# A four-layer image kernel: L1 folded into the spectral layer through linearity, layer norm and MLP re-ordered by tile, the last attention unit in a bank of its own, fillers taken out

## The chip, the cores and the metric

The kernel runs on all 8 cores of one Trainium2 chip. Each core takes one image of 16x16 tokens with 192 channels, and every core runs the same program on its own image; the cores do not exchange anything. The metric is the device time in microseconds of the slowest core. All data is float32.

## What is computed

Four layers follow one another, each adding to the residual x:

```
L0:  x = x + proj(window_attention(ln(x)));  x = x + gelu(ln(x) @ w1 + b1) @ w2 + b2
L1:  h = ln(x) @ W1 + b1;  h = h * sigmoid(1.702 * h);  x = x + (h @ W2 + b2)      # 12 hidden channels
L2:  X = rfft2(x);  o1 = relu(complex_mix(X, w1) + b1);  o2 = softshrink(complex_mix(o1, w2) + b2, 0.01)
     x = irfft2(o2) + x                                   # 8 blocks of 24 channels, 16 x 9 modes
L3:  as L0, with its own weights
```

The windows have 14x14 tokens, so that a 16x16 image gives one full window and three padded ones; there are 12 heads of 16 channels, and relative positions are added to the scores.

## The kernel before

The 256 tokens are two tiles of 128 partitions. Six streams are written out by hand, one for each engine, in `build` (L1154 to L1271): SP issues the DMAs, POOL fills constants and places border keys, PE multiplies, ACT and DVE share the work between. Semaphores are the only order between engines; each engine works strictly in its own order.

**Attention block** (`attention_block`, used for L0 and L3). `front_pe` (L445) transposes both normalised tiles, waits for both saved tiles, multiplies queries and keys with 256 columns at a time (L457), then the relative positions (L469) and values (L479). `front_act` (L891) saves the two transposed tiles (L266), loads the Exp table (L893, which goes through `load_table`, L202), copies queries and keys. The relative positions of L0 come by eight DMAs on SP's queue behind a zeroed tile, and behind these come the value weights, the key constants and the value bias along channels (L1168 to L1172), which POOL copies into the padded values (L398) and ACT needs before the border values (L920). Sixteen units of heads are then scored, exponentiated by ACT (L929), transposed by PE (L572) into the PSUM banks 4 and 6 in turn and saved to SBUF (L377) by ACT or DVE. Each bank is written again two units later, so `transposes` waits at L566 for the save of unit u-2. After the last unit come the corner outputs (L627), the inverse sums (L588, L811), the border and full outputs (L613, L598), the division (L818) and the projection (L636).

**Norm and MLP**. `mlp_dve` (L860) works tile by tile: tile 0 is added, normalised and saved while tile 1 is still on its way; its reciprocal root for tile 1 comes from POOL (L244). `mlp_pe` (L683) has the list STEPS: hidden blocks 0 and 1 are multiplied for tile 0 alone, then tile 1 is transposed and multiplied, and blocks 2 to 5 take both tiles (L705); the second products (L695) are interleaved. `mlp_act` (L946) loads the Gelu table before it saves the first tile.

**L1** (`bottleneck`, L975). Both tiles are normalised, transposed and saved; W1 is the stationary operand and the 12 hidden channels are the rows of the result (L1003); ACT takes the sigmoid (L1017), DVE gates (L1029), PE multiplies with W2 (L1008) and DVE adds to x (L1034). DVE has also added the bias b2 along channels (L1027).

**L2** (`fourier`, L1040). Once x holds L1's result, PE takes the spectrum (L1081), ACT saves it (L1109), two complex mixes run on PE (L1062 to L1065) for two halves of the channels, ACT adds each bias in evictions for the real and the imaginary part (L1113, L1119), DVE clips and subtracts (L1127, L1130), PE transposes (L1094), DVE saves (L1133), PE goes back to tokens (L1101) and DVE adds to x (L1138) and takes the moments for L3.

**Fillers**. `keep_warm(n, bank)` (L189) issues n products of a zero operand whose result nobody reads. Each fp32 product is two records in the trace.

Of the kernel before, what the change touches and what calls it, by code (L numbers as in the profile page):

```python
# [13 lines left out]
ACT = mybir.ActivationFunctionType  # L14
ALU = mybir.AluOpType
# [46 lines left out]
STEPS = [(0, (0,)), (1, (0,)), (0, (1,)), (1, (1,))] + [(f, (0, 1)) for f in range(2, FT)]  # L62
# [9 lines left out]
for _name, _n in (("ident", 128), ("vectors", 2 * len(VECTORS)), ("q_masks", 4), ("rel_masks", 2), ("L0_k_b", 2), ("L3_k_b", 2), ("L0_b1", FT), ("L3_b1", FT), ("L1_b1", 1),  # L72
                  ("L2_biases", 8)):
    START[_name] = (sum(n for _, n in START.values()), _n)
START_COLS = sum(n for _, n in START.values())

ALONG = ("L0_v_b", "L3_v_b", "L0_mlp_b2", "L1_b2", "L3_mlp_b2")
# [35 lines left out]
def build(nc, a, out):  # L113
    with ExitStack() as ctx:
# [167 lines left out]
        def attention_block(L, first, stored):  # L282
# [30 lines left out]
            N1 = Norm(L + "_ln1", 0 if first else 3, EPS[L], L + "_ln1_g", L + "_ln1_b", (0, 1, 2, 3))  # L313
            N2 = Norm(L + "_ln2", 1 if first else 4, EPS[L], L + "_ln2_g", L + "_ln2_b", (0, 1, 2, 3))
# [40 lines left out]
            PT = [ps[0:HALF, (4, 6)[u % 2], :] for u in range(UNITS)]  # L355
# [89 lines left out]
            def front_pe(pe):  # L445
                for t in range(TILES):
                    N1.transposes_pe(pe, t)
                keep_warm(2 if first else 3, REL_BANKS[1])
                N1.wait_saved(pe)
                pe.wait_ge(ones_set, 2)  # L450
                pe.wait_ge(q_loaded, 16 * len(q_loads))

                for bank, at, done in ((Q_BANKS[0], 0, q_product), (Q_BANKS[1], 128, q_product), (K_BANK, 256, k_product)):
                    if done is k_product:
                        pe.wait_ge(k_loaded, 16 * len(k_loads))
                    for k in range(2):
                        mm = nc.tensor.matmul(ps[:, bank, 0:TOK], w_qkv[0:CH + 1 - k, k, at:at + 128],  # L457
                                              xnT[0:CH + 1 - k, k, :], start=k == 0, stop=k == 1)
                    mm.then_inc(done, 1)
# [96 lines left out]
            def transposes(pe, u):  # L556
# [8 lines left out]
                if u >= 2:  # L565
                    pe.wait_ge(pt_saved[by_vector(u - 2)], saves(u - 2, by_vector(u - 2)))  # L566
# [116 lines left out]
            def mlp_pe(pe):  # L683
                pe.wait_ge(o_saved, OUTS)
                projection(pe, 0, 1).then_inc(proj_done, 1)
                pe.wait_ge(corner_saved, 2)
                projection(pe, 1, 1).then_inc(proj_done, 1)
                keep_warm(5, IDLE_BANKS[0])
                N2.transposes_pe(pe, 0)
                keep_warm(2, IDLE_BANKS[1])  # L690
                N2.wait_saved(pe, 0)
                pe.wait_ge(mlp_loaded, 16 * len(mlp_loads))

                def second_product(f, t):
                    return nc.tensor.matmul(ps[:, Y_BANKS[t], 0:C], hT[:, f, 128 * t:128 * t + 128], w2[:, f, :],  # L695
                                            start=f == 0, stop=f == FT - 1, skip_group_check=True)

                for step, (f, tiles) in enumerate(STEPS):
                    if step == 2:
                        N2.wait_saved(pe, 1)  # L700
                    if step >= 3:
                        pe.wait_ge(h_saved, step - 2)
                    n = 128 * len(tiles)
                    for k in range(2):
                        mm = nc.tensor.matmul(ps[:, H_BANKS[step % 3], 0:n], w1[:, k, 128 * f:128 * f + 128],  # L705
                                              xnT[0:CH, k, 128 * tiles[0]:128 * tiles[0] + n], start=k == 0, stop=k == 1)
                    mm.then_inc(h_product, 1)
                    if step == 1:
                        N2.transposes_pe(pe, 1)
                    if 2 <= step < len(STEPS) - 1:  # L710
                        pe.wait_ge(h_saved, step - 1)
                        for t in STEPS[step - 2][1]:
                            second_product(STEPS[step - 2][0], t)

                for t in range(TILES):
                    for f in range(FT - 3, FT):
                        pe.wait_ge(h_saved, f + len(STEPS) - FT + 1)
                        mm = second_product(f, t)
                    mm.then_inc(y_product, 1)
# [23 lines left out]
            def front_dve(dve):  # L743
                if first:
                    for t in range(TILES):
                        dve.wait_ge(x_loaded[t], 16)
                        N1.moments_dve(dve, t)
                for t in range(TILES):
                    N1.rstd_dve(dve, t)
                    N1.normalise_dve(dve, t)  # L750
                dve.wait_ge(start_loaded, 16)
                N1.save_dve(dve)
# [67 lines left out]

            def copy_corner_dve(dve):
# [11 lines left out]
            def attention_dve(dve):  # L833
# [22 lines left out]
                save_outputs_dve(dve, 1)  # L856
                dve.wait_ge(o_saved, 2)
                save_corner_dve(dve, slice(1, 2))

            def mlp_dve(dve, next_norm):  # L860
                def attention_added(t):
# [3 lines left out]

                attention_added(0)
                dve.wait_ge(attn_added, 1)
                N2.moments_dve(dve, 0)
                attention_added(1)
                N2.rstd_dve(dve, 0)  # L870
                N2.normalise_dve(dve, 0)
                dve.wait_ge(attn_added, 2)
                N2.moments_dve(dve, 1)
                N2.shifted_dve(dve, 1)
                N2.save_dve(dve, [0])
                N2.normalise_dve(dve, 1)
                N2.save_dve(dve, [1])
# [68 lines left out]
            def mlp_act(act):  # L946
                load_table(ACT.Gelu, 3 if first else 9)
                N2.save_act(act, [0])
                for step, (f, tiles) in enumerate(STEPS):
                    n = 128 * len(tiles)  # L950
                    act.wait_ge(h_product, step + 1)
                    nc.scalar.activation(hT[:, f, 128 * tiles[0]:128 * tiles[0] + n], ps[:, H_BANKS[step % 3], 0:n],  # L952
                                         ACT.Gelu, bias=b1[:, f:f + 1]).then_inc(h_saved, 1)
                    if step == 1:
                        N2.save_act(act, [1])
# [19 lines left out]
        def bottleneck():  # L975

            weights = sb("L1_weights", [CH, 2 * HID + C])
            w1 = weights[:, 0:2 * HID].rearrange("p (k n) -> p k n", k=2)
            w2 = weights[0:HID, 2 * HID:]
            b1, out_bias = constants("L1_b1", HID), along_channels("L1_b2")  # L980
            scaled_b1 = sb("L1_scaled_b1", [HID, 1])
            hid = sb("L1_hid", [HID, 2, TOK])
# [3 lines left out]
            scaled, h_product, sigmoid_done = sem("L1_bias_scaled"), sem("L1_h_product"), sem("L1_sigmoid_done")  # L986
            gated, biased = sem("L1_gated"), sem("L1_bias_added")
            y_product, y_added = sem("L1_y_product"), sem("L1_y_added")
            H_BANK, Y_BANKS, IDLE_BANK = 2, (0, 1), 3
# [5 lines left out]
            def pe_part(pe):  # L995
                keep_warm(7, IDLE_BANK)
                for t in range(TILES):
# [4 lines left out]
                for k in range(2):  # L1002
                    mm = nc.tensor.matmul(ps[0:HID, H_BANK, 0:TOK], w1[:, k, :], xnT[0:CH, k, :], start=k == 0, stop=k == 1)  # L1003
                mm.then_inc(h_product, 1)
                keep_warm(4, IDLE_BANK)
                pe.wait_ge(gated, 1)
                for t in range(TILES):
                    nc.tensor.matmul(ps[:, Y_BANKS[t], 0:C], hid[:, 1, 128 * t:128 * t + 128], w2,  # L1008
                                     start=True, stop=True).then_inc(y_product, 1)

            def act_part(act):
                nc.scalar.mul(scaled_b1[:, :], b1, SWISH).then_inc(scaled, 1)
                load_table(ACT.Sigmoid, 5)
                N.save_act(act)
                act.wait_ge(scaled, 1)
                act.wait_ge(h_product, 1)
                nc.scalar.activation(hid[:, 0, :], ps[0:HID, H_BANK, 0:TOK], ACT.Sigmoid, bias=scaled_b1[:, :], scale=SWISH  # L1017
                                     ).then_inc(sigmoid_done, 1)
                load_table(ACT.Sqrt, 6)

            def dve_part(dve):
# [3 lines left out]
                dve.wait_ge(along_loaded[1], 16)  # L1025
                for t in range(TILES):
                    nc.vector.tensor_tensor(x_res[:, t, :], x_res[:, t, :], out_bias, ALU.add).then_inc(biased, 1)  # L1027
                dve.wait_ge(sigmoid_done, 1)
                nc.vector.scalar_tensor_tensor(hid[:, 1, :], ps[0:HID, H_BANK, 0:TOK], b1, hid[:, 0, :],  # L1029
                                               ALU.add, ALU.mult).then_inc(gated, 1)  # L1030
                for t in range(TILES):
                    dve.wait_ge(y_product, t + 1)
                    dve.wait_ge(biased, t + 1)
                    nc.vector.tensor_tensor(x_res[:, t, :], x_res[:, t, :], ps[:, Y_BANKS[t], 0:C], ALU.add  # L1034
                                            ).then_inc(y_added, 1)
# [314 lines left out]
```

## Time and profile before

| what | value |
|---|---|
| three timed runs | 124.49, 124.98, 125.02 us; median 124.98 us |
| the profiled execution's own time | 124.08 us |
| its span, first to last instruction | 122.3 us on the slowest core (core 7); 122.0 to 122.3 us on all |
| busy, core 7 | PE 113.3 us, ACT 75.6, DVE 66.5, POOL 39.6 |
| mean granted TensorE clock | 1.000 on six cores, 0.998 on two |

The span is 1.8 us shorter than the execution's own time; that part lies before the first and behind the last instruction. Record times are from the start of the span. A PE row that says "x12" with a time covers the stretch from the first start to the last end.

### The profile page before, as it was taken

How to read it: one execution, taken by the hardware profiler on the slowest of the kernel's cores; microseconds unless marked ns; L12 is line 12 of the kernel's file. 1: busy time of each engine (PE TensorE's matmuls, PEld its weight loads, DVE VectorE, ACT ScalarE, POOL GpSimd, SP SyncE). 2: the span in 40 equal slices, each digit the busy share in tenths (PEclk: the TensorE clock that was granted, in tenths of full speed). 3: DMA queues.
4: the chain of work that ended last, by engine and by line, in shares of the span. 5: the costliest groups of instructions: out<-in, count | busy, mean ns of one | idle time of the engine just before them, and what ended most of it. 6: DMA issues, size and time to landing. Idle time of an engine off the chain costs nothing.

```text
span 122.3 us, 3392 instructions; the slowest of 8 cores (122.0 to 122.3 us)
## 1 busy us (share of the span) xinstructions
PE 113.3 (93%) x1320; PEld 92.7 (76%) x1320; DVE 66.5 (54%) x180; ACT 75.6 (62%) x238; POOL 39.6 (32%) x105
## 2 busy tenths in 40 slices
PE   6999999899999689998999999999999999968991
PEld 6977997575768579894778998898766576857980
DVE  5655377789764730078403482527878885563011
ACT  4187299999775644443546018829999976575330
POOL 8699705034510187038400003550105251010000
PEclk9999999999999999999999999999999999999999
DMA  3627789200068921279000000000000000000001
GB/s 93 114 43 125 169 160 217 79 5 0 10 113 145 255 78 22 41 169 279 10 0 0 5 0 0 0 5 0 3 0 5 0 5 3 5 0 0 0 0 64
DMA packets 6691, 6.80 MB, mean 56 GB/s; under 512 B 722, under 2 KB 5970, under 8 KB 6676
## 3 DMA queue, kind: packets, MB, share of 16 engines
q1 hardware_dynamic: 6532, 6.49, 23.9%
q8 instruction: 10, 0.16, 0.5%
q10 hardware_dynamic: 144, 0.10, 0.3%
q14 instruction: 5, 0.04, 0.1%
HBM read 6.39 MB, written 0.20 MB: 54 GB/s over the span
## 4 chain that ended last, share of the span: by engine, by line
PE 57%; ACT 17%; SPq 6%; DVE 6%; DMA 6%; issue 3%; POOL 2%; ACTq 0%; POOLq 0%
PE ps L705 9%; ACT probs L929 8%; PE ps L572 7%; SPq L197 6%; PE ps L695 6%; DMA vectors_along_channels<-in_along 6%; PE ps L192 5%; PE ps L598 4%; PE ps L535 4%; PE ps L457 2%; PE ps L552 2%; ACT L202 2%; PE ps L636 2%; PE ps L1101 2%; PE ps L1081 2%
## 5 line engine op out<-in xcount | busy, mean ns | idle before, releaser
L929 ACT ACTIVATE probs<-ps,neg_max 112x196 f32<-112x196 f32 (+1 forms) x64 | 26.7, 454 | 0.5 <-DVE neg_max L768 0.5
L192 PE MATMUL ps<-idle_operand 128*128 128x128 f32 x122 | 18.7, 304 | 1.0 <-DVE idle_operand L1260 1.0
L768 DVE TENSOR_REDUCE neg_max<-ps 112x2 f32<-112x392 f32 (+1 forms) x32 | 16.7, 560 | 4.6 <-PE ps L535 3.3
L192 PEld LDWEIGHTS ps<-idle_operand 128*128 128x128 f32 x122 | 17.2, 217 | 1.7 <-DVE idle_operand L1260 1.0
L572 PE MATMUL ps<-constants_and_vectors,probs 112*98 112x112 f32 (+1 forms) x128 | 17.0, 268 | 0.5 <-ACT probsT L377 0.5
L572 PEld LDWEIGHTS ps<-constants_and_vectors,probs 112*98 112x98 f32 (+1 forms) x128 | 12.1, 127 | 5.1 <-issue 3.5
L929 ACT ACTIVATION_READ_ACCUMULATOR probs<-ps,neg_max 112x1 f32 (+1 forms) x64 | 15.1, 236 | 0.0
L705 PE MATMUL ps<-xnT,L_w 96*128 96x128 f32 (+1 forms) x64 | 13.1, 332 | 1.9 <-ACT xnT L266 1.9
L952 ACT ACTIVATE hT<-ps,constants_and_vectors 128x128 f32<-128x128 f32 (+1 forms) x16 | 6.7, 421 | 10.8 <-PE ps L705 10.6
L705 PEld LDWEIGHTS ps<-xnT,L_w 96*128 96x128 f32 x64 | 10.0, 190 | 3.2 <-ACT xnT L266 2.8
L202 ACT ACT_TABLE_LOAD x9 | 11.5, 1283 | 1.3 <-PEq L1341 1.2
L377 DVE COPY probsT<-ps 98x448 f32<-98x448 f32 (+1 forms) x16 | 9.9, 632 | 1.4 <-PE ps L572 1.4
L535 PE MATMUL ps<-k_pair,q_pair 64*112 64x196 f32 x96 | 10.5, 344 | 0.0
L695 PE MATMUL ps<-L_w,hT 128*128 128x192 f32 x48 | 10.1, 330 | 0.0
L884 DVE TENSOR_TENSOR x_res<-x_res,ps 128x192 f32<-128x192 f32 x4 | 1.4, 355 | 15.4 <-PE ps L695 15.4
L377 ACT COPY probsT<-ps 98x448 f32<-98x448 f32 (+1 forms) x16 | 8.8, 559 | 1.4 <-PE ps L572 1.3
L535 PEld LDWEIGHTS ps<-k_pair,q_pair 64*112 64x112 f32 x96 | 7.4, 172 | 2.4 <-issue 1.5
L773 POOL TENSOR_SCALAR probs<-probs,border_inv 128x196 f32<-128x196 f32 x8 | 7.2, 902 | 6.3 <-DVE border_inv L778 6.0
L695 PEld LDWEIGHTS ps<-L_w,hT 128*128 128x128 f32 x48 | 8.1, 190 | 0.8 <-ACT hT L952 0.4
L244 POOL TENSOR_TENSOR L_ln_rstd<-L_ln_std,exponent 128x1 f32<-128x1 f32 x4 | 2.3, 580 | 18.6 <-DVE L_ln_std L239 18.6
L389 POOL COPY k_pair<-constants_and_vectors 32x1176 f32<-32x1176 f32 (+1 forms) x8 | 7.3, 918 | 2.0 <-DVE x_n L249 1.7
L732 DVE SCALAR_TENSOR_TENSOR q_pair<-ps,constants_and_vectors,q_pair 128x256 f32<-128x256 f32 x12 | 5.2, 478 | 4.4 <-PE ps L506 4.4
(114 smaller groups left out, 185.1 us busy)
## 6 DMA issues: line engine op xcount, KB each, us to landing
L_w<-in_L_conv_mlp_w SPq DMA_DIRECT2D x4, 576.0 KB, 7.7
k_pair<-in_key_onehot SPq DMA_DIRECT2D x6, 98.0 KB, 3.5
L_rel_pos<-in_L_rel_pos SPq DMA_DIRECT2D x16, 24.5 KB, 2.4
L_w_qkv<-in_L_qkv SPq DMA_DIRECT2D x2, 192.0 KB
L_w_proj<-in_L_proj SPq DMA_DIRECT2D x2, 192.0 KB, 5.0
vectors_along_channels<-in_along SPq DMA_DIRECT2D x1, 384.0 KB, 6.1
L_w_qkv<-in_L_qkv SPq DMA_DIRECT2D x2, 144.0 KB, 2.6
dft<-in_dft SPq DMA_DIRECT2D x1, 288.0 KB, 8.0
```

The source lines that it names most:

```text
L192: nc.tensor.matmul(ps[:, bank, 0:128], idle[:, :], idle[:, :], start=True, stop=True)
L197: queue.dma_start(dst, src).then_inc(done, 16)
L202: nc.scalar.activation(unused[:, n:n + 1], epsilon[:, 0:1], function)
L377: copy(probsT[:, u, 0:cols], PT[u][:, 0:cols]).then_inc(pt_saved[by_vector(u)], 1)
L389: nc.gpsimd.tensor_copy(k_pair[rows, slots, 1:WINDOWS, :].rearrange("c s w k -> c s (w k)"), k_bias[rows, 0:n].rearrange("c (s o) -> c s o ...
L535: mm = nc.tensor.matmul(S[bank][0:QHALF, t, :], q_pair[rows, par, slot, QHALF * t:QHALF * t + QHALF], k_pair[rows, slot, 0, :], start=True ...
L572: mm = nc.tensor.transpose(PT[u][:, at:at + q], probs[0:q, u % RING, t, HALF * k:HALF * k + HALF], start[0:q, 0:q])
L695: return nc.tensor.matmul(ps[:, Y_BANKS[t], 0:C], hT[:, f, 128 * t:128 * t + 128], w2[:, f, :], start=f == 0, stop=f == FT - 1, skip_group ...
L705: mm = nc.tensor.matmul(ps[:, H_BANKS[step % 3], 0:n], w1[:, k, 128 * f:128 * f + 128], xnT[0:CH, k, 128 * tiles[0]:128 * tiles[0] + n], s ...
L768: nc.vector.tensor_reduce(neg_max[0:rows, u % RING, :], S[s_bank(u)][0:rows, :, :], AXX, ALU.max, negate=True).then_inc(max_done, 1)
L773: op(probs[:, u % RING, t, :], probs[:, u % RING, t, :], border_inv[:, u % RING, t:t + 1], None, ALU.mult).then_inc(border_ready[t], 1)
L929: ex = nc.scalar.activation(probs[0:rows, u % RING, t, :], S[s_bank(u)][0:rows, t, :], ACT.Exp, bias=neg_max[0:rows, u % RING, t:t + 1], a ...
```

## The change

- **Norm before attention**: `front_pe` transposes tile 0, issues two fillers, multiplies tile 0's queries, transposes tile 1, multiplies tile 0's keys and then all of tile 1, in products of 128 columns. In L3 tile 0 is normalised before tile 1's image is added. `front_act` takes the standard deviations itself; in L0 it saves both tiles before the Exp table, in L3 it loads the table between them.
- **One of L0's eight relative-position DMAs** goes to ACT's queue, ahead of its standard deviations.
- **Last unit**: its transposed probabilities go to bank 2, and it waits for no save.
- **Last division** is made in two halves of 128 tokens.
- **MLP**: both tiles are normalised, transposed and saved before the first product; six equal steps of 256 columns; 7 fillers in place of 5; both standard deviations from ACT with DVE's reciprocal; the Gelu table behind the saves.
- **L1 and L2**: the spectrum of x without L1's result is taken while L1's norm runs. The hidden activations have tokens in rows, with a 13th column of ones for b2. Their spectrum (13 rows) times W2 is added to the spectrum in PSUM, and W2 times the transposed activations is added to the image in PSUM; x itself is not updated by L1. Biases of both mixes are a 97th row of the weights against a row of ones (real part) and zeros (imaginary part) in the spectra, set by four POOL memsets. ACT takes one Relu for both parts; the second mix is read by DVE directly from PSUM.
- **Fillers**: all 13 of L1 and all 9 of L2 go; the 9 ahead of L3 become 3, and its next 3 become 2.

```diff
-            PT = [ps[0:HALF, (4, 6)[u % 2], :] for u in range(UNITS)]
+            PT = [ps[0:HALF, (4, 6)[u % 2] if u < UNITS - 1 else 2, :] for u in range(UNITS)]
...
             def front_pe(pe):
-                for t in range(TILES):
-                    N1.transposes_pe(pe, t)
-                keep_warm(2 if first else 3, REL_BANKS[1])
-                N1.wait_saved(pe)
+                N1.transposes_pe(pe, 0)
+                keep_warm(2, REL_BANKS[1])
+                N1.wait_saved(pe, 0)
...
+                for t in range(TILES):
+                    for n, (bank, at, done) in enumerate(products):
+                        if n == 2:
+                            pe.wait_ge(k_loaded, 16 * len(k_loads))
+                            if t == 0:
+                                N1.transposes_pe(pe, 1)
+                        tokens = slice(128 * t, 128 * t + 128)
...
+                    if t == 0:
+                        N1.wait_saved(pe, 1)
...
-                if u >= 2:
+                if 2 <= u < UNITS - 1:
                     pe.wait_ge(pt_saved[by_vector(u - 2)], saves(u - 2, by_vector(u - 2)))
...
-                keep_warm(5, IDLE_BANKS[0])
-                N2.transposes_pe(pe, 0)
+                keep_warm(7, IDLE_BANKS[0])
+                for t in range(TILES):
+                    N2.transposes_pe(pe, t)
                 keep_warm(2, IDLE_BANKS[1])
-                N2.wait_saved(pe, 0)
+                N2.wait_saved(pe)
...
+                for f in range(FT):
+                    if f >= 3:
+                        pe.wait_ge(h_saved, f - 2)
                     for k in range(2):
+                        mm = nc.tensor.matmul(ps[:, H_BANKS[f % 3], 0:TOK], w1[:, k, 128 * f:128 * f + 128],
+                                              xnT[0:CH, k, :], start=k == 0, stop=k == 1)
...
             def front_act(act):
-                N1.save_act(act)
-                load_table(ACT.Exp, 1 if first else 7)
+                N1.std_act(act, 0)
+                if first:
+                    N1.std_act(act, 1)
+                act.wait_ge(start_loaded, 16)
+                N1.save_act(act, [0])
+                if first:
+                    N1.save_act(act, [1])
+                    load_table(ACT.Exp, 1)
+                else:
+                    N1.std_act(act, 1)
+                    load_table(ACT.Exp, 7)
+                    N1.save_act(act, [1])
...
             def mlp_act(act):
+                N2.save_act(act)
                 load_table(ACT.Gelu, 3 if first else 9)
...
-            def pe_part(pe):
-                keep_warm(7, IDLE_BANK)
-                for t in range(TILES):
-                    N.transposes_pe(pe, t)
-                keep_warm(2, IDLE_BANK)
+            def pe_part(pe, spectrum_of_x, dft):
+                spectrum_of_x(pe, 0)
+                spectrum_of_x(pe, 1, [0])
+                N.transposes_pe(pe, 0)
+                spectrum_of_x(pe, 1, [1])
+                N.transposes_pe(pe, 1)
                 N.wait_saved(pe)
                 pe.wait_ge(loaded, 16 * len(loads))
-                for k in range(2):
-                    mm = nc.tensor.matmul(ps[0:HID, H_BANK, 0:TOK], w1[:, k, :], xnT[0:CH, k, :], start=k == 0, stop=k == 1)
+                for t in range(TILES):
+                    for k in range(2):
+                        mm = nc.tensor.matmul(hidden[:, t, :], xnT[0:CH + 1 - k, k, 128 * t:128 * t + 128],
+                                              w1[0:CH + 1 - k, k, :], start=k == 0, stop=k == 1, skip_group_check=True)
                 mm.then_inc(h_product, 1)
-                keep_warm(4, IDLE_BANK)
                 pe.wait_ge(gated, 1)
                 for t in range(TILES):
-                    nc.tensor.matmul(ps[:, Y_BANKS[t], 0:C], hid[:, 1, 128 * t:128 * t + 128], w2,
-                                     start=True, stop=True).then_inc(y_product, 1)
+                    mm = nc.tensor.matmul(ps[0:HID + 1, G_BANK, 0:2 * MODES], hid[:, t, :], dft[:, t, :],
+                                          start=t == 0, stop=t == TILES - 1)
+                mm.then_inc(g_product, 1)
+                for t in range(TILES):
+                    mm = nc.tensor.transpose(ps[0:HID + 1, HT_BANK, 128 * t:128 * t + 128], hid[:, t, :], ident)
+                mm.then_inc(hid_turned, 1)
...
+            def add_to_spectrum(pe, c, dst):
+                pe.wait_ge(g_saved, 1)
+                return nc.tensor.matmul(dst, w2[:, c * CH:(c + 1) * CH], hid_spec[:, :], start=False, stop=True,
+                                        skip_group_check=True)
+
+            def add_to_image(pe, t, dst):
+                pe.wait_ge(hidT_saved, 1)
+                return nc.tensor.matmul(dst, hidT[:, 128 * t:128 * t + 128], w2, start=True, stop=False,
+                                        skip_group_check=True)
...
-                    dve.wait_ge(r2, 2 * c + 2)
-                    nc.vector.tensor_scalar(clip[:, c, :], spec2[:, c, :], -SHRINK, SHRINK, ALU.max, ALU.min
+                    dve.wait_ge(m2, c + 1)
+                    nc.vector.tensor_scalar(clip[:, c, :], ps[0:CH, M2_BANKS[c], 0:2 * MODES], -SHRINK, SHRINK, ALU.max, ALU.min
...
-                load(A0, "rel")
+                waits.append((A0["rel"][1], 16 * len(A0["rel"][0])))
+                issue(sp, A0["rel"][0][:7], A0["rel"][1])
...
-                keep_warm(9, 5)
+                keep_warm(3, 5)
...
+                act.wait_ge(A0["rel_pos_zeroed"], 2)
+                issue(act, A0["rel"][0][7:], A0["rel"][1])
```

## Rows read from the trace of the kernel before

**Rows 1.** The page: busy time, and the chain that ended last by engine.
```profile
PE 113.3 (93%) x1320; PEld 92.7 (76%) x1320; DVE 66.5 (54%) x180; ACT 75.6 (62%) x238; POOL 39.6 (32%) x105
...
PE 57%; ACT 17%; SPq 6%; DVE 6%; DMA 6%; issue 3%; POOL 2%; ACTq 0%; POOLq 0%
```

**Rows 2.** The chain in order of time: start us, us, what; L0.
```profile
11.87 6.96 DMA vectors_along_channels<-in_along
...
20.24 0.31 ACT v_win L920
...
34.88 0.51 ACT probsT L377
...
35.53 0.56 PE ps L572 x4
...
47.25 0.33 PE ps L695 x2
```

**Rows 3.** The timeline (start us, us, engine, line), L0's front.
```profile
1.04 4.98 PE L192 MATMUL ps<-idle_operand 128*128 128x128 f32 x22 [1.04 <-DVE idle_operand L1260]
...
6.34 0.80 ACT L266 ACTIVATE xnT<-ps,constants_and_vectors 96x128 f32<-96x128 f32 x2 [1.68 <-PE ps L259]
...
7.16 1.28 ACT L202 ACT_TABLE_LOAD   x1
...
8.57 0.35 ACT L896 COPY qT<-ps 128x256 f32<-128x256 f32 x1
...
10.14 1.54 PEld L469 LDWEIGHTS ps<-L_rel_pos,qT 128*32 128x32 f32 x64 [0.48 <-DMA L_rel_pos<-in_L_rel_pos]
```

**Rows 4.** The timeline, L0's attention end, norm and MLP.
```profile
34.70 0.37 PEld L572 LDWEIGHTS ps<-constants_and_vectors,probs 112*98 112x98 f32 x4 [0.19 <-issue]
...
39.41 0.35 DVE L863 TENSOR_TENSOR x_res<-x_res,ps 128x192 f32<-128x192 f32 x1 [0.53 <-PE ps L636]
...
42.62 0.82 PE L705 MATMUL ps<-xnT,L_w 96*128 96x128 f32 x5 [0.38 <-ACT xnT L266]
...
44.59 0.70 PE L705 MATMUL ps<-xnT,L_w 96*128 96x128 f32 x4 [0.59 <-ACT xnT L266]
...
52.35 0.35 DVE L884 TENSOR_TENSOR x_res<-x_res,ps 128x192 f32<-128x192 f32 x1 [7.37 <-PE ps L695]
```

**Rows 5.** The timeline, L1 and L2.
```profile
56.72 1.03 PE L1003 MATMUL ps<-xnT,L_weights 96*12 96x256 f32 x4
...
58.87 0.91 PE L1008 MATMUL ps<-L_weights,L_hid 12*128 12x192 f32 x4
...
60.23 2.18 PE L1081 MATMUL ps<-dft,x_res 128*96 128x288 f32 x8
61.54 0.40 ACT L1109 COPY spectrum<-ps 96x288 f32<-96x288 f32 x1 [1.71 <-PE ps L1081]
...
65.38 0.64 ACT L1119 ACTIVATE mixed<-ps,constants_and_vectors 96x144 f32<-96x144 f32 x2 [0.33 <-PE ps L1065]
```

**Rows 6.** The timeline, the end of L2 and L3's front.
```profile
68.89 2.22 PE L1101 MATMUL ps<-spectrum_T,idft 96*128 96x192 f32 x12
...
70.94 2.17 PE L192 MATMUL ps<-idle_operand 128*128 128x128 f32 x18
...
77.04 1.74 PE L469 MATMUL ps<-L_rel_pos,qT 128*32 128x112 f32 x64
```

**Rows 7.** The groups by line and shape.
```profile
L1133 DVE COPY spectrum_T<-ps 96x288 f32<-96x288 f32 x2 | 0.9, 450 | 0.2 <-PE ps L1094 0.2
...
L1127 DVE TENSOR_SCALAR clipped<-mixed 96x288 f32<-96x288 f32 x2 | 0.6, 306 | 6.1 <-ACT mixed L1119 6.1
...
L1017 ACT ACTIVATE L_hid<-ps,L_scaled_b 12x256 f32<-12x256 f32 x1 | 0.5, 466 | 1.2 <-PE ps L1003 1.2
```

**Rows 8.** Stretches: PE, PEld, DVE, ACT, POOL busy, granted clock, DMA, GB/s.
```profile
55.00:58.00 3.00, 2.50 (x14) 1.39 (x15) 2.48 (x5) 1.06 (x3) 2.46 (x3) 1.00 0.99 286
121.00:122.00 1.00, 0.00 (x0) 0.00 (x0) 0.00 (x0) 0.00 (x0) 0.00 (x0) 0.93 0.30 98
```

More of the change, by code:

```diff
@@ L946, in mlp_act @@
             def mlp_act(act):
+                N2.save_act(act)
                 load_table(ACT.Gelu, 3 if first else 9)
[L948 to L955, printed above, removed]
+                for f in range(FT):
+                    act.wait_ge(h_product, f + 1)
+                    nc.scalar.activation(hT[:, f, :], ps[:, H_BANKS[f % 3], 0:TOK], ACT.Gelu, bias=b1[:, f:f + 1]
+                                         ).then_inc(h_saved, 1)
             def store_sp(sp):
@@ L1011, in act_part @@
+                mm.then_inc(g_product, 1)
+                for t in range(TILES):
+                    mm = nc.tensor.transpose(ps[0:HID + 1, HT_BANK, 128 * t:128 * t + 128], hid[:, t, :], ident)
+                mm.then_inc(hid_turned, 1)
             def act_part(act):
-                nc.scalar.mul(scaled_b1[:, :], b1, SWISH).then_inc(scaled, 1)
                 load_table(ACT.Sigmoid, 5)
                 N.save_act(act)
-                act.wait_ge(scaled, 1)
                 act.wait_ge(h_product, 1)
-                nc.scalar.activation(hid[:, 0, :], ps[0:HID, H_BANK, 0:TOK], ACT.Sigmoid, bias=scaled_b1[:, :], scale=SWISH
-                                     ).then_inc(sigmoid_done, 1)
+                nc.scalar.activation(gate[:, :, :], hidden, ACT.Sigmoid, scale=SWISH).then_inc(sigmoid_done, 1)
@@ L1031, in dve_part @@
[L1031 to L1035, printed above, removed]
+                nc.vector.tensor_tensor(hid[:, :, 0:HID], hidden, gate[:, :, :], ALU.mult).then_inc(gated, 1)
+                dve.wait_ge(g_product, 1)
+                nc.vector.tensor_copy(hid_spec[:, :], ps[0:HID + 1, G_BANK, 0:2 * MODES]).then_inc(g_saved, 1)
@@ L1066, in mix, with bias_rows_pool @@
                                         skip_group_check=True)
+            def bias_rows_pool(pool):
+                for n, tile in enumerate((spec, spec1)):
+                    for part in range(2):
+                        if n or part:
+                            pool.wait_ge(rows_set, 2 * n + part)
+                        nc.gpsimd.memset(tile[CH:CH + 1, :, part * MODES:(part + 1) * MODES], 1.0 - part
+                                         ).then_inc(rows_set, 1)
             def negate_pool(pool):
@@ L1325, in layout @@
             blocks[b, :, n, :, :, b, :] = w[:, b].transpose(1, 0, 3, 2)
[L1326 to L1327 removed]
+    shared["L2_weights"] = np.concatenate([blocks.reshape(CH, 4, 2 * CH), biases.reshape(1, 4, 2 * CH)])
     a["vectors"] = np.concatenate([pairs(columns[n]) for n in VECTORS], 1)
```

214 lines of the change are left out of this document (105 added, 109 removed).

## The prediction

> **What bounds the kernel now.** I read the page first: PE is busy for 93% of the span and 57% of the chain that ended last is PE's [rows 1]. That share hides what matters here, because fillers and products that wait in line count as busy. So I went to the chain in order of time and then to the timeline of each stage that the diff touches. In L0 the chain runs down SP's DMA queue to the load of the value bias (issued 11.87, landed 18.83), through POOL to ACT's border values at 20.24 [rows 2]; ACT's own exponentials reach that point only 0.16 us earlier (the timeline names 0.16 us of idle there). From there it is a relay of ACT, PE and DVE. At the attention's end ACT saves unit 13 until 35.39 and only then PE may turn unit 15 at 35.53 [rows 2]. L1 and L2 are almost serial: each product waits for an eviction. The reader should look there for latencies, not for busy shares.
>
> **Prices used.** A 128-column record of an fp32 product follows the next after 0.112 us at full clock: 18 fillers ahead of L3 span 2.17 us, less 0.27 for the last, over 17 steps [rows 6]. A product is two records: 0.22 for 128 columns, 0.33 for 192 [rows 2], 0.43 for 256 (1.03 less 0.38 over 3 steps is 0.217 a record, [rows 5]), 0.50 for 288 (2.18 less 0.42 over 7, [rows 5]). Where a price in the steps below has no row of its own it is the length of the same instruction elsewhere in the timeline.
>
> **1. L0's front.** Before, tile 0's and 1's saves end at 7.14, the Exp table is loaded at 7.16 and the first query copy starts at 8.57, so a table costs 1.41 us on ACT; the relative products start at 10.14 [rows 3]. Now PE multiplies tile 0 from about 6.84 (6.34 + 0.45 for one save) for 8 x 0.112 = 0.90, turns tile 1, seen by ACT 0.48 later at 8.22; its save ends at 8.69, the table lets ACT go at 10.10, and two copies of 0.35 end at 10.79. The relative products start at 10.83, 0.69 later than before, though the DMA they waited for comes 0.58 earlier (one issue of 0.58 less on SP). That earlier queue also brings the bias 0.6 us sooner, so it no longer binds; ACT does, 0.69 - 0.16 = **+0.53**. ACT's DMA issue of 0.4 to 0.6 us starts when the zeroing ends at 3.39 and can put off the standard deviation from 3.91 to 4.0; PE is still in its fillers until 5.7, so it costs nothing. POOL's four memsets of one row lie in its wait before the key fill (4.28 to 5.47) and cost nothing, or some tenths of POOL time whose first user, the values at 11.8, has over 1 us to spare. The bounds: 0 if the table or the turn overlaps better, +0.9 if the slowest core is one whose clock rises late.
>
> The Trainium skill (ScalarE: Activation LUTs, What ACT_TABLE_LOAD costs) puts a switch of tables at 1.28 us plus a drain of 1.38. By that rule the moved table would cost some 1.25 us more here and the sum would be -1.4. The trace disagrees, since the next copy starts 1.41 us after the load began [rows 3], so this gets no chance below.
>
> **2. The last unit's bank, twice.** PE has turned unit 14 from 34.70 in 0.37 [rows 4] and unit 15's exponential ends at 34.88, so unit 15 can go at 35.09 in place of 35.53: **-0.44** in L0 and the same in L3. The corner products behind it need unit 13's save, done at 35.39, before 35.58: late enough. Bounds: 0 and -0.5.
>
> **3. Norm and MLP, twice.** From the first residual add (39.41, [rows 4]) DVE now does both tiles' adds and moments (to 41.21), the second standard deviation (0.30) ends at 41.55, and tile 1 is normalised at 42.38. Its transpose is seen 0.54 later, a save takes 0.45, and the first product starts at 43.40, against 42.62 before [rows 4]: +0.78. The Gelu table now lies behind the saves and ends at 44.8; the hidden product of block 0 is there at 44.4, but PE needs the result only after three blocks, at 46.0: nothing. Then PE runs six hidden blocks of two 0.43 products, 6 x 0.86, six second products of 0.33, and tile 0's last three (0.98) with 0.38 to the reader, 8.5 us to DVE's add, plus 0.05 for the last Gelu: 51.92 in place of 52.35 [rows 4]. The old order lost 0.6 us before 44.59 waiting for tile 1 [rows 4] and some tenths in its half steps. Together **-0.43** in each of L0 and L3; bounds +0.3 (half of the latencies of the norm missed) and -0.8. The split division gains nothing, because PE is in the first projections until 0.1 us after the save.
>
> **4. L1.** The spectrum of x is four products of 0.50. They lie where fillers lay, between the last second product and tile 1's transposes, and move nothing. The new hidden products have 12 moving columns but reload 128 columns eight times: 8 x 0.11 = 0.88, like the old 4 x 0.215. No gain there. The sigmoid has 24 columns for 256; between nothing and its old 0.466 [rows 7] I take 0.22, since ACT's 128x1 forms take 0.20, and likewise 0.20 for DVE's gate, old 0.47: the product behind it starts at 58.35 in place of 58.87 [rows 5]. Then come a spectrum of 4 records (0.97 + 0.34 to its reader, as 60.23 to 61.54 shows for four), a DVE copy of 0.45, two records and 0.34: ACT's spectrum copy at 61.00, not 61.54 [rows 5]: **-0.54**. Bounds -0.2 and -0.9.
>
> **5. L2.** The mixes stay 0.97 each. ACT's pair of evictions after mix 2 (0.65 with the gap to DVE 0.68, [rows 5]) goes; DVE's clip reads PSUM, for which the nearest row is the 96x288 copy at 0.450 in place of 0.306 [rows 7], +0.15 for each half. PE's two image products (0.65) sit in DVE's shadow except for some 0.4 us before the first transposes, which DVE's second half covers. Going through: mix 2's second half seen at 65.58, DVE 0.45 + 0.48, transposes seen 0.5 later, a copy of 0.45: the back product starts at 67.60, not 68.89 [rows 6]. After L1's 0.54 this is **-0.75**. Bounds -0.4 and -1.0.
>
> **6. L3's front.** From the back product to the relative products it was 77.04 - 68.89 = 8.15 us. Now DVE's and ACT's single steps lead to tile 0's saves at 72.2, PE 0.90, tile 1 turned and saved (0.48 + 0.47), 0.90, a copy: 7.96. **-0.19**; bounds +0.5 and -0.6. The Exp table (1.41) is done at about 73.6, just when tile 1's transpose arrives.
>
> **Sum.** 0.53 - 0.44 - 0.43 - 0.54 - 0.75 - 0.19 - 0.44 - 0.43 = -2.7 us. The profiled execution (124.08, span 122.3) becomes 121.4 with a span of 119.6. The median of the runs shown is 124.98, 0.9 above that execution, and I carry the same difference: **122.3 us**.
>
> **Rivals.**
> *The clock falls without fillers (0.27).* Place: between tile 1's transposes in L1 (55.9) and the hidden spectrum (58.35) PE has nothing but tiny products, then gaps of 0.6 and 0.3 us. There the kernel before had six fillers, and the clock was 1.00 [rows 8]. For it: the clock is granted by what PE did before. The first 22 records of the kernel took 4.98 us [rows 3], 0.224 a record, twice the 0.112 of later, so they ran at 1.2 GHz, and core 7's clock falls inside 121.0 to 122.0 [rows 8], 2 us after its last product. Against it: PE is never wholly idle for over 0.8 us, and five of eight cores show no fall in the 2 us at the end. Price: the hidden spectrum (0.97), its products (0.97) and four mixes (3.9) are 5.8 us of products on the path, and each runs twice as long for as long as the clock is low: +2.5 if it is low for half of them, +5 for nearly all. The point of decision is 2.7 us of such products. Result 124.8 to 127.3, that is, no change or slower. The Trainium skill (TensorE: Matmul & The Clock Gate, Part 1) says that the slow state is the default and activity releases it; by that rule this rival is the one to fear, and the two ends of the trace agree with it.
>
> *The norms eat it (0.13).* If steps 1, 3 and 6 go by their bad bounds (+0.9, +0.3 twice, +0.5), what is left is 2.0 - 0.88 - 1.29 = -0.2: 124.8 us. For it: the staggered order before was made of fewer waits per tile; against: each term follows row by row.
>
> *L0's front costs nothing (0.10):* the bias load, not ACT, was the bound, and a DMA queue that starts 0.6 us sooner lets everything behind it move: 121.4 us.
>
> **Chances.** The forecast has 0.50, the clock 0.27, the norms 0.13, the free front 0.10. About 0.5% (0.6 us) is what a measurement of this kernel can tell from no change. Of the clock's share two thirds are slower, of the norms' most is the same; the forecast and the free front are faster: faster 0.69, same 0.13, slower 0.18. The range 121.1 to 125.6 takes in the free front and the small end of the clock's price.
>
> **What would show it.** Right: L0's first exponential about 0.7 us later; PE's unit 15 directly behind unit 14; the first L705 0.8 us later after the first residual add but an even run of 256-column steps; spectrum copy 0.5 us nearer to L1's norm; no ACT between mix 2 and the clip; clock 1.00 in L1 and L2. Wrong: a clock near 0.5 in any core's L1 or L2, mixes of 2 us in place of 0.97, or L0's exponentials no later than before.

## The result and the profile after

The changed kernel takes 134.68 us (median of 4 runs, 133.58 to 136.41) where the kernel before takes 125.0. The ratio is 1.0749, 95% interval 1.0649 to 1.085: slower by 7.5%. Some executions of these kernels show a lower granted clock on one die and take longer; ratios and intervals leave them out, medians and ranges do not. The forecast was 122.3 with a range up to 125.6. Both the sign and the range are wrong.

The page of the changed kernel's profiled execution (133.58 us, span 131.8 on core 3; all cores 128.4 to 131.8). First comes busy time, then the granted clock and the DMA share in 40 slices of 3.3 us, then the chain by engine.

```profile
PE 118.4 (90%) x1292; PEld 94.8 (72%) x1292; DVE 65.6 (50%) x181; ACT 73.0 (55%) x229; POOL 39.9 (30%) x107
...
PEclk9999999999999999998555595999999999999999
DMA  4649792000460001629600000000000000000001
...
PE 58%; DMA 16%; ACT 14%; DVE 4%; POOL 2%; issue 2%; SPq 1%; ACTq 0%
```

Two things are new against [rows 1]. DMA holds 16% of the chain where it held 6%, and the clock row has five slices at 5. Busy shares say nothing of either: PE is busy for 90% against 93%. The chain in order of time shows one piece that no step of the prediction had:

```profile
34.78 21.54 DMA L_weights<-in_L_weights
56.40 1.17 POOL L_weights L1111
57.57 1.16 POOL v_win L397 x4
58.73 0.54 POOL L_ln_rstd L243
...
61.40 1.75 PE ps L1028 x8
...
66.37 2.20 PE ps L1061 x4
...
78.08 3.68 PE ps L1146 x12
...
87.22 1.74 PE ps L475 x64
```

L2's weights are issued at 34.78 and land at 56.32, after 21.5 us. POOL waits for them to negate a block (L1111), and behind that instruction in POOL's order lie the value-bias copies and L1's reciprocal roots. In the kernel before, the same load landed 10.0 us after its issue, and POOL did not wait for it. The line of that load among the DMA issues (KB, us to landing), then SP's and POOL's lines of the timeline:

```profile
L_weights<-in_L_weights SPq DMA_DIRECT2D x1, 288.0 KB, 10.0
...
34.43 3.32 SPq L197 DMA_DIRECT2D L_w_qkv<-in_L_qkv  x4
...
45.84 1.17 POOL L1070 TENSOR_SCALAR L_weights<-L_weights 96x384 f32<-96x384 f32 x1
```

The timeline of the changed kernel (start us, us, engine, line) shows SP's queue and the start of L1:

```profile
33.12 0.38 SPq L196 DMA_DIRECT2D L_weights<-in_L_weights  x1
...
34.78 2.39 SPq L196 DMA_DIRECT2D L_weights<-in_L_weights  x1
37.21 15.88 SPq L196 DMA_DIRECT2D L_w_qkv<-in_L_qkv  x4
...
52.10 0.35 DVE L897 TENSOR_TENSOR x_res<-x_res,ps 128x192 f32<-128x192 f32 x1 [8.17 <-PE ps L703]
...
56.37 1.70 PE L1119 MATMUL ps<-dft,x_res 128*96 128x288 f32 x6 [3.32 <-DMA L_weights<-in_L_weights]
56.40 1.17 POOL L1111 TENSOR_SCALAR L_weights<-L_weights 97x384 f32<-97x384 f32 x1 [11.11 <-DMA L_weights<-in_L_weights]
...
59.30 0.90 DVE L248 TENSOR_SCALAR x_n<-x_res,L_ln_moments,L_ln_rstd 128x192 f32<-128x192 f32 x2 [4.96 <-POOL L_ln_rstd L243]
```

Layer 0 ends on time: the last add is at 52.10 (52.35 before, [rows 4]). Then DVE waits 4.96 us for a reciprocal root. PE waits for the load as well, 3.32 us ahead of the first six records of the spectrum of x, but it is through with them at 58.07, before DVE has its root. Stretches of the same core (length in us; PE, PEld, DVE, ACT, POOL busy; granted clock, DMA share, GB/s):

```profile
46.00:48.00 2.00, 2.00 (x12) 1.87 (x11) 0.00 (x0) 0.57 (x3) 0.00 (x0) 1.00 0.07 22
...
61.60:75.30 13.70, 13.10 (x39) 8.18 (x39) 1.70 (x5) 3.28 (x7) 2.38 (x3) 0.50 0.23 56
...
78.70:82.10 3.40, 3.40 (x13) 3.40 (x13) 1.74 (x6) 0.30 (x1) 0.00 (x0) 0.50 0.00 0
```

The first line is a core whose DMA engines are busy for 0.07, about one in sixteen (0.0625), and move 22 GB/s. The other two are the clock at its lower level, 1.2 GHz, for 13.7 and again 3.4 us. All eight cores fall: cores 0, 2 and 5 for 13.7 us, the others for 17.1 in all. So there are two suspects, a load and the clock, and in the changed kernel they come together.

### The profile page after: what moved, and what is told of

Read it like the earlier page. It is cut to its first block, busy times and chain, and to the rows that moved or that the text cites. A ratio compares the mean times of both kernels' runs of the same rounds, so it can differ in the third digit from the quotient of the medians.

```text
span 131.8 us, 3339 instructions; the slowest of 8 cores (128.4 to 131.8 us)
## 1 busy us (share of the span) xinstructions
PE 118.4 (90%) x1292; PEld 94.8 (72%) x1292; DVE 65.6 (50%) x181; ACT 73.0 (55%) x229; POOL 39.9 (30%) x107
## 4 chain that ended last, share of the span: by engine, by line
PE 58%; DMA 16%; ACT 14%; DVE 4%; POOL 2%; issue 2%; SPq 1%; ACTq 0%
DMA L_weights<-in_L_weights 16%; ACT probs L952 8%; PE ps L578 7%; PE ps L191 5%; PE ps L710 4%; PE ps L541 4%; PE ps L604 3%; PE ps L703 3%; PE ps L1094 3%; PE ps L1146 3%; PE ps L512 3%; PE ps L475 3%; PE ps L485 2%; PE ps L558 2%; PE ps L459 2%; ACT L201 2%
## 5 line engine op out<-in xcount | busy, mean ns | idle before, releaser
L191 PE MATMUL ps<-idle_operand 128*128 128x128 f32 x72 | 12.4, 332 | 1.0 <-DVE idle_operand L1301 1.0
L191 PEld LDWEIGHTS ps<-idle_operand 128*128 128x128 f32 x72 | 11.9, 248 | 1.1 <-DVE idle_operand L1301 1.0
L265 ACT ACTIVATE xnT<-ps,constants_and_vectors 96x128 f32<-96x128 f32 x10 | 4.5, 455 | 14.1 <-PE ps L258 14.1
L201 ACT ACT_TABLE_LOAD x9 | 11.5, 1283 | 1.3 <-PEq L1385 1.2
L710 PE MATMUL ps<-xnT,L_w 96*128 96x256 f32 x48 | 11.9, 383 | 0.2
L710 PEld LDWEIGHTS ps<-xnT,L_w 96*128 96x128 f32 x48 | 8.8, 189 | 1.4 <-ACT xnT L265 0.6
L974 ACT ACTIVATE hT<-ps,constants_and_vectors 128x256 f32<-128x256 f32 x12 | 5.7, 473 | 7.4 <-PE ps L710 7.4
L229 ACT ACTIVATE L_ln_std<-L_ln_moments,epsilon 128x1 f32<-128x1 f32 x8 | 2.3, 295 | 13.5 <-DVE L_ln_moments L224 13.5
L703 PE MATMUL ps<-L_w,hT 128*128 128x192 f32 x48 | 9.5, 330 | 0.0
L406 POOL COPY x_win<-xnT 96x56 f32<-96x56 f32 (+2 forms) x8 | 2.0, 281 | 21.5 <-ACT xnT L265 21.5
```

The source lines that it names most:

```text
L191: nc.tensor.matmul(ps[:, bank, 0:128], idle[:, :], idle[:, :], start=True, stop=True)
L201: nc.scalar.activation(unused[:, n:n + 1], epsilon[:, 0:1], function)
L265: nc.scalar.activation(xnT[0:CH, 0, 128 * t:128 * t + 128], self.turned(t, 0), ACT.Identity, scale=vector(self.gain, 0), bias=vector(self. ...
L710: mm = nc.tensor.matmul(ps[:, H_BANKS[f % 3], 0:TOK], w1[:, k, 128 * f:128 * f + 128], xnT[0:CH, k, :], start=k == 0, stop=k == 1)
L974: nc.scalar.activation(hT[:, f, :], ps[:, H_BANKS[f % 3], 0:TOK], ACT.Gelu, bias=b1[:, f:f + 1]).then_inc(h_saved, 1)
```

## Experiments

Line numbers differ by a few from kernel to kernel. "The nine fillers" are those of the first diff below.

**Undo each suspect, and both.** `split` loads each 97-row weight tensor as 96 rows and 1 row; `split_fill` adds nine fillers in L1 and L2; `fill` adds the fillers alone; `before_nofill` takes the 22 fillers of L1 and L2 out of the kernel before.

```diff
+loads = [(weights[0:CH, :], a["L1_weights"][0:CH]), (weights[CH:CH + 1, :], a["L1_weights"][CH:CH + 1])]
...                                # split: L2's weights alike
+keep_warm(2, 5)                   # ahead of N.wait_saved in L1
+keep_warm(3, 5)                   # ahead of pe.wait_ge(gated, 1)
+keep_warm(2, 1)                   # behind hid_turned
+keep_warm(2, 5)                   # ahead of pe.wait_ge(sT, 2), the back product
```

> The changed kernel, with its two loads of 97 rows (weights of L1, weights of L2) each issued as one load of 96 rows and one of the last row. Theory W (the 97-row load lands late, 21.5 us after its issue, PE stands still for 3.3 us ahead of L1, POOL's chain is 4.4 us late, and only this idle time takes the clock down): the load lands in about 10 us as before, the clock stays at 1.00 in L1 and L2 and the time is 122.3 us. Theory C (the missing fillers take the clock down whatever the loads do): the load lands early too, but the clock falls in L1 all the same, and the time is 125 to 130 us.

> As split, and with nine fillers (2 ahead of the wait for the saved tiles, 3 ahead of the gate, 2 behind the turned hidden activations, 2 ahead of the back product). Both theories: about 122.3 us, clock 1.00 throughout. If it is well above 123, a step of the predicted sum is wrong besides.

> The changed kernel with the same nine fillers and the 97-row loads as they are. Theory W: the fillers stand behind the wait for the load, so PE is idle before them and the clock falls all the same: 128 us or more. Theory C: the fillers hold the clock, and only the wait of 4.4 us is left: 126 to 127 us.

> The kernel before without its 13 fillers in L1 and its 9 in L2, nothing else changed. Theory C: the clock falls to 0.50 in L1 or L2 in most cores and the time is 127 us or more. Theory W: the gaps of at most 1 us do not matter, the clock stays at 1.00 and the time is 124.5 to 125.2, the before's own.

| kernel | median us | ratio to before, 95% | mean clock by core |
|---|---|---|---|
| changed kernel | 134.68 | 1.0749 [1.0649, 1.085] | 0.934 to 0.948 |
| fill | 130.25 | 1.038 [1.0329, 1.0431] | 0.960 to 0.986 |
| split | 127.17 | 1.0113 [1.0073, 1.0153] | 0.945 to 0.972 |
| split_fill | 122.39 | 0.977 [0.9729, 0.981] | 1.000 |
| before_nofill | 130.85 | 1.0419 [1.0367, 1.0472] | 0.934 to 0.960 |

Each suspect stands alone. The load is early again in `split` (POOL negates at 44.5 to 45.3 in all cores), and still the clock falls in every core, so it does not need the late load. One stretch of `split`, core 2, same columns:

```profile
58.00:65.00 7.00, 6.85 (x17) 3.33 (x18) 0.86 (x3) 2.23 (x5) 1.31 (x2) 0.53 0.00 1
```

Without fillers the clock costs 127.17 - 122.39 = 4.8 us; the slow load, with fillers, costs 130.25 - 122.39 = 7.9 us, part of which is again clock. The part can be told: in the executions of `fill` at 129.81 and 129.92 us two cores each kept the clock at 1.000, with spans of 124.5 to 125.3, against a median span of 119.6 in `split_fill`. So the load by itself costs 4.9 to 5.7 us of span, and the rest comes with the clock of the cores that fall. Together they cost 12.3 us. The kernel before loses 5.6 us when its fillers go, so the clock's price does not hang on the rest of the change. One stretch of `before_nofill`, core 2, same columns:

```profile
60.00:65.00 5.00, 4.18 (x10) 2.72 (x11) 0.94 (x3) 1.46 (x3) 0.79 (x2) 0.50 0.07 22
```

With fillers the slow load alone still puts POOL at the head of the chain (`fill`, in order of time):

```profile
34.79 21.95 DMA L_weights<-in_L_weights
56.82 1.17 POOL L_weights L1114
```

**Why is the load slow?** 97 rows against 96 leaves two readings: any tensor over 96 rows is slow, or 97 in particular. `rows98` is the changed kernel with the nine fillers and both tensors padded to 98 rows, one load each. `before_97rows` is the kernel before with one row of padding in L2's weights and nothing else.

```diff
+fw = sb("L2_weights", [CH + 2, 2, 2, 3, CH])      # rows98; L1_weights alike
+fw = sb("L2_weights", [CH + 1, 2, 2, 3, CH])      # before_97rows
```

> The changed kernel with the nine fillers; both weight tensors have a 98th row of zeros that nothing uses, and each is loaded whole in one load of 98 rows. Theory D (the load is slow because 97 rows have no divisor by which they can be spread over the 16 DMA engines): 98 = 14 x 7 spreads over many engines, the load lands in about 10 us and the time is that of split_fill, 122.4 us. Rival (any load of more than 96 rows, or of a count that is no multiple of 16, is slow): the load still lands about 21 us after its issue and the time is about 130 us, that of fill.

> The kernel before, with all its fillers; only the weights of L2 get a 97th row of zeros that nothing uses and are loaded in one load of 97 rows. Theory W: it lands at about 55 us; PE needs it at 60, but POOL waits for it with the negation, and the reciprocal roots of L1's norm stand behind that and the value fill, so L1's norm is about 4 us late, PE is idle over 3 us with the seven fillers used up, and the clock falls: 129 us or more. If only the wait counts: 128.5 to 129.5 us with the clock at 1.00. Rival (the load matters only to the changed order of PE, where it stands ahead of L1): 125.2 us.

`rows98` takes 122.11 us (ratio 0.9717, 0.9653 to 0.9781), clock 1.000. Its SP queue in the timeline, and two of its stretches (columns as above):

```profile
34.57 0.93 SPq L196 DMA_DIRECT2D L_weights<-in_L_weights  x1
35.55 2.45 SPq L196 DMA_DIRECT2D L_w_qkv<-in_L_qkv  x4
```
```profile
38.00:40.00 2.00, 2.00 (x22) 1.69 (x15) 0.97 (x4) 1.24 (x2) 0.00 (x0) 1.00 1.01 226
40.00:42.00 2.00, 1.54 (x14) 1.35 (x13) 1.82 (x9) 0.59 (x2) 0.00 (x0) 1.00 0.95 183
```

With 3 KB more in L2's tensor the core's DMA engines are busy and move 226 GB/s, all loads under way together, where the changed kernel's line of 46 to 48 us shows 22, and 2.45 us of SP for the next four loads in place of 15.88. POOL's negation starts at 45.2. The 373 KB of the two 97-row loads at 22 to 23 GB/s are some 16 to 17 us, an estimate, which is most of the 21.5. The Trainium skill (DMA: Bandwidth & Descriptors, Why a DMA increments its semaphore by 16 and not by 1) says that a transfer from SP's queue runs on the largest number of engines, up to 16, that divides its row count: 16 for 96 rows, 14 for 98, one for 97. The share of 0.07 agrees with one engine. For 98 rows the share of 1.01 shows only that it is no longer one: other loads run at the same time, and no run here tells 14 engines from 16.

In `before_97rows` POOL's negation starts at 51.3 to 52.0 in six cores and at 54.0 and 54.6 in two (45.8 before). From its chain and SP's queue, core 1:

```profile
34.70 19.27 DMA L_weights<-in_L_weights
54.05 1.18 POOL L_weights L1070
```
```profile
34.70 0.72 SPq L197 DMA_DIRECT2D L_weights<-in_L_weights  x1
35.46 15.51 SPq L197 DMA_DIRECT2D L_w_qkv<-in_L_qkv  x4
```

Six cores have spans of 121.8 to 122.4, as before; the two late ones 126.5 and 129.0, with clocks 0.987 and 0.960. The median is 129.2 (125.22 to 130.75, 4 runs); there is no interval for it, and in the run at 125.22 no core lost time (spans 121.8 to 123.4), so the price in time is seen in single cores only. One useless row reproduces the slow load in all eight cores, and it also shows the cliff: a negation at 52 costs nothing, one at 54 costs 4 us or more, clock included.

**Which of the two 97-row loads?** `l2_split_only` has the nine fillers and splits L2's weights alone; L1's 82 KB (the expectation has 65) stay at 97 rows.

```diff
+(fw[0:CH, :, :, 0:2, :], a["L2_weights"][0:CH]), (fw[CH:CH + 1, :, :, 0:2, :], a["L2_weights"][CH:CH + 1])
```

> As the changed kernel with the nine fillers and only L2's weights loaded as 96 rows and 1 row; L1's weights (65 KB) stay one load of 97 rows. Theory (what hurts is how long L2's large 97-row load keeps the engines and SP's queue, 21.5 us): this kernel is as fast as the one with both loads split, 122.4 us within 0.5 us, POOL's negation of L2's weights before 46 us, clock 1.00. Rival (every 97-row load hurts, also a small one): L1's load lands over 5 us late and keeps the later loads back, so the time lies between 122.8 and 126.

It takes 122.2 us (0.977, 0.9711 to 0.9829), clock 1.000 on all cores, and POOL negates at 44.6 to 46.4: L1's load is harmless for the time, the large one is the cause.

**Are all nine fillers needed?** `fill_l1_only` is `split_fill` without the two ahead of the back product.

```diff
-keep_warm(2, 5)
 pe.wait_ge(sT, 2)
```

> As split_fill without the two fillers ahead of L2's back product; the seven of L1 stay. Theory (the clock is lost in L1 alone, where the tiny hidden products stand): 122.4 us, clock 1.00. Rival (L2's end needs its own): the clock falls near 68 to 72 in some cores and the time is 123.5 us or more.

It takes 123.53 us (0.9807, 0.9708 to 0.9907). In the profiled execution four cores stay at clock 1.000 with spans of 119.5 to 120.1, and four fall to 0.986 with 121.0 to 121.4. Core 6, timeline and stretch:

```profile
67.62 3.90 PE L1151 MATMUL ps<-spectrum_T,idft 96*128 96x192 f32 x12 [0.65 <-DVE spectrum_T L1174]
```
```profile
68.00:72.00 4.00, 4.00 (x18) 4.00 (x18) 1.70 (x6) 0.29 (x1) 0.00 (x0) 0.60 0.00 0
```

The twelve back products take 3.90 us in place of 2.22 [rows 6]. The fall costs each of the four cores some 1.4 us of span. In time the two fillers are worth about 1.1 us, by the ratio of 0.9717 of `rows98` in the same comparison, but the intervals overlap.

**The size of the bank term.** `old_last_bank` is `split_fill` with the last unit back in bank 6 behind unit 13's save.

```diff
+PT = [ps[0:HALF, (4, 6)[u % 2], :] for u in range(UNITS)]
+if u >= 2:
```

> As the changed kernel with both loads split and nine fillers, but the last attention unit's probabilities go to bank 6 again and wait for unit 13's save, in L0 and L3. Theory (the own bank saves 0.44 us in each layer, as forecast): 0.9 us over 122.4, so 123.3, ratio 0.984. Rival (L3's attention was as long in the changed kernel as before, so the bank gains in L0 alone or nothing): 122.4 to 122.8, ratio 0.977 to 0.980.

It takes 122.81 us (0.9828, 0.9779 to 0.9876) beside 122.2 for `l2_split_only` in the same comparison: 0.6 us for both layers, with intervals that overlap. The spans agree: their median over cores and executions is 120.7 against 119.9. The traces are sharper. The chain of `old_last_bank` in both layers:

```profile
35.91 0.51 ACT probsT L376
36.55 0.56 PE ps L578 x4
37.11 0.61 PE ps L633 x43
...
100.86 0.51 ACT probsT L376
101.50 0.56 PE ps L578 x4
102.06 0.61 PE ps L633 x41
```

From L0's corner products to L3's it is 64.95 us here and 64.54 in `split_fill` (36.43 to 100.97), so in L3 the bank is worth 0.41, close to the 0.44 of step 2.

**The Exp table in L0.** `early_exp` is `split_fill` and `best` is `rows98`, each with the table loaded between the two saves of L0.

```diff
 N1.save_act(act, [0])
 if first:
-    N1.save_act(act, [1])
     load_table(ACT.Exp, 1)
+    N1.save_act(act, [1])
```

> As split_fill, but L0's Exp table is loaded between the saves of tile 0 and tile 1 in place of behind both. Theory (step 1 of the prediction: the table behind the second save puts off L0's queries by the 1.4 us that it takes, and ACT passes on what lies beyond the arrival of the bias): ACT is free between 7.1 and 8.5, so the relative products start about 0.9 us sooner and the time falls by 0.7 to 1.0 us against split_fill, to about 121.5. Rival (L0's front is bound by PE or the DMAs): no change, 122.4.

> As the changed kernel with the nine fillers, both weight tensors padded to 98 rows, and L0's Exp table loaded between the two saves. Theory (the parts add up): 0.4 to 0.9 us under the 122.1 of 98 rows alone, so 121.2 to 121.7, ratio 0.969 to 0.973, L0's border values at about 20.6. Rival (L0's front then waits for the bias load or the second save): 122.0 to 122.3, ratio 0.974 or more.

`early_exp` takes 121.97 us (0.9721, 0.9646 to 0.9795) beside 122.11 for `rows98` in the same comparison; `best` takes 122.09 (0.9764, 0.9715 to 0.9814) beside 122.2 for `l2_split_only`. The forecast gains, 0.7 to 1.0 us for the first and 0.4 to 0.9 for the second, are not there. In the timeline of `best` the first exponential comes 0.29 earlier than `split_fill`'s 17.79:

```profile
7.11 1.28 ACT L201 ACT_TABLE_LOAD   x1
...
10.79 1.74 PE L475 MATMUL ps<-L_rel_pos,qT 128*32 128x112 f32 x64
...
17.50 0.42 ACT L952 ACTIVATE probs<-ps,neg_max 112x196 f32<-112x196 f32 x1 [0.26 <-DVE neg_max L780]
18.10 1.20 POOL L397 COPY v_win<-vectors_along_channels 98x192 f32<-98x192 f32 x4 [2.68 <-DMA vectors_along_channels<-in_along]
```

POOL's bias copies then end at 19.3, ahead of ACT, so nothing else binds here. But 0.3 us is too small for these intervals: a gain of that size is neither shown nor excluded. The version to keep is `rows98` or `l2_split_only`, 2.3 to 2.8% faster than before.

## Why the prediction was wrong

The step that failed is one that was never made: steps 4 and 5 take the weights of L1 and L2 as landed in time, and so put the change of their loads at nothing without a reason. Of the added bias row the text priced four POOL memsets and the mixes ("stay 0.97 each"); it did not price the loads that grew from 96 to 97 rows. Their issue stands on SP's queue in L0's attention, far from the stages that the sum walked through, and L2's load had over 6 us of slack before. Grown by a row, it took 21.5 us in place of 10.0 and cost 4.9 us before L1's hidden products. The code itself held the hint: the projection weights (`w_qkv`) also have 97 rows and are loaded as 96 and 1. The range could not cover it, because no bound and no rival had a load in it.

The second failure is the weight of a rival, not its mechanism. "The clock falls without fillers" had 0.27 and a price of 2.5 to 5 us, that is 124.8 to 127.3. `split`, which is that rival in pure form, gives 127.17, at its dear end, and every one of its eight cores falls, from 57.6 to 60.6 us on, for 6.8 to 13.7 us in all. PE's longest wait between 54 and 62 us is 0.55 us in every core's timeline, so the argument against it, that PE is never wholly idle for over 0.8 us, was true and protected nothing. The Trainium skill (TensorE: Matmul & The Clock Gate, Part 1) has the slow state as the default that activity releases, and these traces agree. The price counted only L1's and L2's products; the low clock also reaches the back products (78.7 to 82.1 in the changed kernel) and, in core 4 of `split`, the front of L3 until 76.8. The chances do not fit this price either: 0.69 for faster takes in a third of this rival's 0.27, though nothing in 124.8 to 127.3 is clearly faster.

What the two causes cost can be laid out stage by stage. `split_fill`, core 5, is the same code without them, and its chain reads:

```profile
39.70 0.37 DVE x_res L883
...
43.48 2.85 PE ps L710 x12
...
56.46 1.06 PE ps L1029 x8
...
67.65 1.26 PE ps L1151 x6
...
75.75 1.74 PE ps L475 x64
...
104.54 0.37 DVE x_res L883
```

To the hidden products of L1 the changed kernel needs 61.40 against 56.46: 4.94 us of load, with this core's clock still at 1.00. From there to the back product it takes 16.68 against 11.19: 5.49 us, nearly all of it clock. From there to L3's relative positions 9.14 against 8.10: 1.04, clock again. The sum is 11.5, the difference of the spans (131.8 and 120.3); behind L3's front nothing is lost.

The rest of the sum can be read from `split_fill` against the rows of before, term by term:

| step | forecast us | measured us | from |
|---|---|---|---|
| 1, L0's front | +0.53 | +0.76 | first border values 21.00, not 20.24 [rows 2] |
| 2, bank, L0's attention | -0.44 | -0.47 | first add 39.70, not 39.41 [rows 4], less step 1 |
| 3, norm and MLP, L0 | -0.43 | -0.55 | 39.70 to 52.09; 39.41 to 52.35 |
| 4, L1 | -0.54 | -0.41 | 52.09 to 60.87; 52.35 to 61.54 |
| 5, L2 | -0.75 | -0.57 | 60.87 to 67.65; 61.54 to 68.89 |
| 6, L3's front | -0.19 | -0.05 | 67.65 to 75.75; 68.89 to 77.04 |
| 2, L3's attention | -0.44 | -0.11 | 75.75 to 104.54; 77.04 to 105.94 |
| 3, L3's norm, MLP, end | -0.43 | -0.60 | to the span's end |
| sum | -2.7 | -2.0 | spans 120.3 and 122.3 |

The medians differ by 125.23 - 122.39 = 2.8 us. That this meets the forecast of 122.3 is luck: the forecast was for another kernel, and the spans moved by 2.0, not 2.7. Every term lies within the bounds it was given, and the misses are 0.03 to 0.33.

Step 1 was mis-sized by 0.23: the first exponential comes 1.07 later (17.79 in `split_fill`, 16.72 before), not 0.7. One statement in it holds only in some cores: that the bias load "no longer binds". In step 5 the parts that the text lists add up to 67.46, not 67.60. Two timelines show the two regimes, `split_fill` core 5 and then `l2_split_only` core 4:

```profile
7.14 1.16 PE L459 MATMUL ps<-xnT,L_w_qkv 97*128 97x128 f32 x8
...
21.00 0.96 ACT L943 COPY v_win<-ps 28x192 f32<-28x192 f32 x3
```
```profile
14.12 0.43 SPq L1217 DMA_DIRECT2D vectors_along_channels<-in_along  x1
...
21.19 0.98 ACT L943 COPY v_win<-ps 28x192 f32<-28x192 f32 x3 [0.43 <-POOL v_win L397]
```

In the first, tile 0's products start 0.3 later than the 6.84 of the working and take 1.16 for 0.90, and ACT sets the border values. In the second PE starts early (6.38), but SP needs 4.46 us for the six key loads ahead, issues the bias at 14.12 (11.87 before, [rows 2]), and ACT waits 0.43 us for POOL's copies of it.

In L3's attention the bank gave its 0.41 up to the corner products, and 0.30 were lost behind them in this core (3.57 us from the corner products to the first add, 3.27 before). Cores 2 and 4 of `split_fill` lose as much, the other five have 3.26 to 3.27, so the term of -0.11 is that of a core with this loss. The trace has a short stall of PE there; its cause is not settled. "The norms eat it" is refuted: step 3 gave more than forecast in both layers. "L0's front costs nothing" is refuted too.

## What to carry to other kernels

When a change alters the shape of a tensor, price its load as well as its arithmetic: look up the row of the DMA, its queue neighbours and the first instruction that waits for it, and distrust a row count like 97 that no small number divides. When a relay of small operations is made cheaper by removing fillers, the price is not only that of the fillers' own stage: here the low clock lasted into the next one. Take fillers out one group at a time and read the granted clock of every core. Where two suspects come together, undo each alone and then both: here the parts (7.9 and 4.8 us) add up to about the whole (12.3).

## What the runs showed of the hardware

One row of 3 KB turned a 10.0 us load into a 21.5 us load, during which the core's DMA moved 22 to 23 GB/s for long stretches; with one more row it moved 226 GB/s in all and POOL negated at 44.8 to 45.2, no later than before. The cost spread to loads that were not changed: SP needed 15.9 us to issue the four loads behind it, in place of 3.3 (before) or 2.5 (98 rows). Once fallen, the clock stayed at its lower level for 6.8 to 17.1 us in all (`split`, changed kernel), and in the 13.7 us from 61.6 to 75.3 shown above PE was busy for 13.1. Near the edge it differs by core and by execution: with L2's two fillers gone the same program fell in four cores and not in the other four, and in another execution in two.
